# Second norm's statistics on ScalarE, small root steps off GpSimd, and silu of z in half unit 4

**Profile.** How to read it: one execution, slowest core, us unless ns; L and a number is a source line. 1 busy time by engine, 2 the same in 40 slices (tenths; PEclk the granted TensorE clock), 3 DMA queues, 4 the chain that set the end, 5 groups by cost and what they waited for, 6 DMA issues and landing times. The chain is left out here.

```text
span 2678.6 us, 35269 instructions
## 1 busy us (share of the span) xinstructions
PE 2491.4 (93%) x10676; PEld 1523.5 (57%) x10677; DVE 2042.0 (76%) x2163; ACT 1465.2 (55%) x2940; POOL 1944.1 (73%) x944
## 2 busy tenths in 40 slices
PE   4799999999999999999999999987499999999998
PEld 2234444444444444444444444433499999999998
DVE  0599999999999999999999999999333333333333
ACT  2676767767677676776767767764122222222222
POOL 1598999999999999999999999998322222222222
PEclk9899999999999999999999999998699999999999
DMA  1321414224142241422414224131622223222322
GB/s 43 143 95 63 151 39 151 104 74 152 41 150 106 71 152 42 151 104 71 152 42 152 104 69 151 41 142 65 203 47 47 47 47 48 47 47 46 47 46 33
DMA packets 125319, 236.06 MB, mean 88 GB/s; under 512 B 46289, under 2 KB 93426, under 8 KB 108834
## 3 DMA queue, kind: packets, MB, share of 16 engines
q1 hardware_dynamic: 98198, 200.42, 22.1%
q0 software_dynamic: 25984, 34.36, 7.5%
q10 hardware_dynamic: 1036, 0.09, 0.0%
HBM read 182.09 MB, written 53.65 MB: 88 GB/s over the span
## 5 line engine op out<-in xcount | busy, mean ns | idle before, releaser
L564 POOL TENSOR_TENSOR arena<-u,arena 128x2048 f32<-128x2048 f32 x255 | 1156.0, 4534 | 29.4 <-DVE psum L1108 24.7
L1108 DVE TENSOR_TENSOR_SCAN psum<-psum,arena 128x1024 f32<-128x1024 f32 x416 | 950.9, 2286 | 76.0 <-ACT psum L861 73.3
L1548 PE MATMUL psum<-hc,ident 128*128 128x512 f32 x1664 | 812.1, 611 | 65.0 <-DVE hc L1142 64.8
L861 ACT ACTIVATE psum<-delta,a_neg 128x508 f32<-128x508 f32 x1024 | 654.7, 671 | 0.0
L668 POOL DMA_INDIRECT out_dram<-hres,tok_id x135 | 210.2, 1557 | 548.2 <-ACT hres L1040 500.8
L1548 PEld LDWEIGHTS psum<-hc,ident 128*128 128x128 f32 x1664 | 307.3, 194 | 458.2 <-issue 326.9
L1142 DVE TENSOR_TENSOR hc<-psum,arena 128x1024 f32<-128x1024 f32 x416 | 507.6, 1220 | 9.1
L1408 DVE TENSOR_TENSOR z<-psum,xn 128x512 f32<-128x512 f32 x135 | 93.3, 691 | 432.7 <-issue 320.7
L855 ACT ACTIVATE psum<-zeros 128x8 f32<-128x8 f32 x512 | 89.5, 175 | 367.2 <-DVE hc L1142 329.5
L1040 ACT ACTIVATE hres<-psum,tok_w 128x256 f32<-128x256 f32 x135 | 64.1, 475 | 400.4 <-PE psum L1718 385.5
L1501 PE MATMUL psum<-xi,diag_cw 128*128 128x512 f32 x512 | 253.8, 620 | 31.3 <-ACT xi L752 31.3
(11 more groups left out here) (199 smaller groups left out, 2760.8 us busy)
## 6 DMA issues: line engine op xcount, KB each, us to landing
arena<-ssm_rows SPq DMA_DIRECT2D x128, 1024.0 KB, 5.8
delta<-expert_rows SPq DMA_DIRECT2D x135, 129.0 KB, 2.0
h_saved_rows<-hnew SPq DMA_DIRECT2D x16, 512.0 KB, 6.8
hres<-h_saved_rows SPq DMA_DIRECT2D x16, 512.0 KB, 3.5
out_dram<-h SPq DMA_DIRECT2D x16, 512.0 KB, 2.9
draw<-ssm_rows SPq DMA_DIRECT2D x16, 256.0 KB, 3.3
arena<-in_L_ffn_wg_dram SPq DMA_DIRECT2D x8, 512.0 KB, 9.9
arena<-in_L_ffn_wi_dram SPq DMA_DIRECT2D x8, 512.0 KB, 10.4
```

Source lines behind the costliest of these rows:

```text
L564: pool.tensor_tensor(dBx[k % 2], rep, b_rep[:, q * QN:(q + 1) * QN, :], ALU.mult).then_inc(dbx_ready, 1)
L861: last = nc.scalar.activation(o, d, ACT.Exp, scale=a_neg[:, c, n:n + 1])
L1108: nc.vector.tensor_tensor_scan(out_, h, src, 0.0, ALU.mult, ALU.add).then_inc(scan_done, 1)
L1548: last = nc.tensor.matmul(yacc[c % 2], ident[:, :], state[:, i, :], start=False, stop=(nth_sum[k] == LAST_SUM[c] and i == 1))
```

**Starting point.**

| what | value |
|---|---|
| time, median of 3 runs | 2680.59 us (2679.85 to 2681.95) |
| the profiled execution | 2680.39 us, span 2678.6 us |
| busy share: PE, DVE, POOL, ACT | 93%, 76%, 73%, 55% |
| second norm on DVE: BATCH_NORM_STATS2 x64, BATCH_NORM_AGGREGATE x64 | 22.3 us, 5.9 us |
| the power on POOL, two norms, x16 each | 16.5 us and 16.7 us |
| scans (x416) into PSUM on DVE | 950.9 us, mean 2286 ns |
| exponentials on ACT, x1024 | 654.7 us, mean 671 ns |

**Computes.**

```python
h = embed(x)                                   # (64, 128, 256): 64 batches of 128 tokens
xz = layernorm(h) @ W_in                       # 256 -> 2 * 512
xi, z = split(xz)
xc = silu(causal_conv4(xi) + conv_b)
delta_raw, B, C = split(xc @ W_xproj)          # 1, 16, 16
delta = softplus(delta_raw * w_dt + b_dt)
s[t] = exp(delta[t] * A) * s[t-1] + delta[t] * B[t] * xc[t]      # 512 channels x 16 states
y = (sum_n C[t] * s[t] + xc * D) * silu(z)
h = h + y @ W_out
n = layernorm(h)                               # the second norm
gates, experts = top2(softmax(n @ w_gate))
h = h + sum over the 2 experts of gate * ((silu(n @ wg[e]) * (n @ wi[e])) @ wo[e])
```

**Patch.** The statistics of the second norm are made as those of the first: ScalarE sums each row (`sum2`), centres and squares with an accumulator (`square2`), and makes variance plus epsilon; GpSimd keeps only the power, and ScalarE multiplies the mean by it (`shifts`). The last step keeps VectorE's statistics. The token number and the weight of a scattered row are set by ScalarE, the number as a float. The second residual sum moves from k = 10 to k = 7, with its projection from 7 to 6. `silu_z` moves from k = 10 to 4, with one copy of xnt between it and the table load behind it; two `softplus_relu` move from k = 5 and 8 to 1 and 10.

```diff
-            def rsqrt1(g):
-                pool.wait_ge(stat1, g + 1)
-                pool.tensor_scalar(veps[:, 0, :], squares[:, :], 1.0 / C, EPS, ALU.mult, ALU.add).then_inc(pow_step[0], 1)
...
-                pool.tensor_tensor(rstd[:, 0, :], veps[:, 0, :], half[:, :], ALU.pow).then_inc(pow_step[0], 1)
...
-                pool.tensor_tensor(shift[:, 0, :], negm[:, 0, :], rstd[:, 0, :], ALU.mult).then_inc(pow1, 1)
-            def rsqrt2(g):
...
+            def inverse_root(g, which, ready):
+                pool.wait_ge(ready, g + 1)
+                pool.tensor_tensor(rstd[:, which, :], veps[:, which, :], half[:, :], ALU.pow).then_inc(root_ready[which], 1)
...
-                        if k == 2:
-                            first_row(g - 2)
...
+            def variance(g, which, ready):
+                actq.wait_ge(squared[which], g + 1)
+                nc.scalar.activation(veps[:, which, :], squares[:, which, :], ACT.Copy, scale=1.0 / C, bias=EPS)\
+                    .then_inc(ready, 1)
+            def sum2(g, part):
+                actq.wait_ge(h2_ready, 2 * g + part + 1)
+                if part == 0:
+                    actq.wait_ge(xnt_full, NK * min(g + 3, G))
+                    actq.wait_ge(sum_done, HU * g + nth_sum[26] + 1)
+                    ahead(actq, l_full, g)
+                for b in (2 * part, 2 * part + 1):
+                    last = nc.scalar.activation(xn[:, b, :], h2[:, b, :], ACT.Identity, accum_out=total[:, 1, b:b + 1])
+                last.then_inc(summed2, 1)
+            def square2(g, part):
+                pair = slice(2 * part, 2 * part + 2)
+                actq.wait_ge(summed2, 2 * g + part + 1)
+                nc.scalar.activation(negm[:, 1, pair], total[:, 1, pair], ACT.Copy, scale=-1.0 / C).then_inc(centred2, 1)
+                actq.wait_ge(centred2, 2 * g + part + 1)
+                for b in (2 * part, 2 * part + 1):
+                    last = nc.scalar.activation(xn[:, b, :], h2[:, b, :], ACT.Square, bias=negm[:, 1, b:b + 1],
+                                                accum_out=squares[:, 1, b:b + 1])
+                if part == 1:
+                    last.then_inc(squared[1], 1)
+                    variance(g, 1, stat2)
+            def shifts(g, which, done):
+                actq.wait_ge(root_ready[which], g + 1)
+                for b in range(GB):
+                    last = nc.scalar.activation(shift[:, which, b:b + 1], negm[:, which, b:b + 1], ACT.Copy,
+                                                scale=rstd[:, which, b:b + 1])
+                last.then_inc(done, 1)
...
+                    if not last and k == 1:
+                        shifts(g + 1, 0, pow1)
...
-                        if k in (5, 6):
-                            evac_xnt(g + 1, k - 5)
+                        if k == 6:
+                            evac_xnt(g + 1, 1)
...
-                    if k == 10:
+                    if k == 4:
                         silu_z(g)
+                        if not last:
+                            evac_xnt(g + 1, 0)
+                        load_exp_and_ln()
                     if not first:
-                        if k == 5:
-                            softplus_relu(g, 2)
-                        if k == 8:
-                            softplus_relu(g, 3)
+                        if k in (1, 10):
+                            softplus_relu(g, 2 if k == 1 else 3)
+                        if k in (6, 8):
+                            sum2(g - 1, (k - 6) // 2)
+                        if k in (7, 9):
+                            square2(g - 1, (k - 7) // 2)
+                        if k == 13:
+                            shifts(g - 1, 1, pow2)
...
+                    if not first and k == 31:
+                        first_row(g - 1)
...
                         if k == 4:
                             residual(g - 1, 0)
-                        if k == 10:
+                        if k == 7:
                             residual(g - 1, 1)
...
-                        if k == 10:
-                            stats2(g - 1)
-                        if k == 11:
-                            aggregate(g - 1, 1, stat2)
...
-                    if k in (2, 3, 5, 7) and not first:
-                        project_out(g - 1, (0, 0, 1, 1)[(2, 3, 5, 7).index(k)], (2, 3, 5, 7).index(k) % 2)
+                    if k in (2, 3, 5, 6) and not first:
+                        project_out(g - 1, (0, 0, 1, 1)[(2, 3, 5, 6).index(k)], (2, 3, 5, 6).index(k) % 2)
```

More of the change, by code:

```diff
@@ L120, in audio_tower @@
         xn2t = xn[:, :, :].rearrange("p (k b) c -> p k (b c)", k=NK)
[L121 to L124, removed]
+        stat = sb("stat", [P, GB, 6])
+        mv = sb("mv", [P, GB, 2])
+        total = sb("total", [P, 2, GB])
+        squares = sb("squares", [P, 2, GB])
         veps = sb("veps", [P, 2, GB])
@@ L222, in audio_tower @@
         hres_loaded = sem("hres_loaded")
-        stat_step = [sem(f"stat_step{i}") for i in range(2)]
+        last_stats = sem("last_stats")
+        last_means = sem("last_means")
         centred = sem("centred")
+        summed2 = sem("summed2")
+        centred2 = sem("centred2")
         stat1 = sem("stat1")
         stat2 = sem("stat2")
-        pow_step = [sem(f"pow_step{i}") for i in range(2)]
+        squared = [sem(f"squared{i}") for i in range(2)]
+        root_ready = [sem(f"root_ready{i}") for i in range(2)]
         pow1 = sem("pow1")
@@ L283, in audio_tower @@
         first_set = sem("first_set")
-        tok_step = sem("tok_step")
         dv = sem("dv")
@@ L514, in _ @@
             pool.memset(ones_bf[:, :], 1.0).then_inc(s_const, 1)
-            def rsqrt1(g):
-                pool.wait_ge(stat1, g + 1)
-                pool.tensor_scalar(veps[:, 0, :], squares[:, :], 1.0 / C, EPS, ALU.mult, ALU.add).then_inc(pow_step[0], 1)
-                pool.wait_ge(pow_step[0], 2 * g + 1)
-                pool.tensor_tensor(rstd[:, 0, :], veps[:, 0, :], half[:, :], ALU.pow).then_inc(pow_step[0], 1)
-                pool.wait_ge(pow_step[0], 2 * g + 2)
-                pool.tensor_tensor(shift[:, 0, :], negm[:, 0, :], rstd[:, 0, :], ALU.mult).then_inc(pow1, 1)
-            def rsqrt2(g):
[L527 to L533, removed]
+            def inverse_root(g, which, ready):
+                pool.wait_ge(ready, g + 1)
+                pool.tensor_tensor(rstd[:, which, :], veps[:, which, :], half[:, :], ALU.pow).then_inc(root_ready[which], 1)
             def add_delta(g, c):
@@ L564, in make_dbx @@
                 pool.tensor_tensor(dBx[k % 2], rep, b_rep[:, q * QN:(q + 1) * QN, :], ALU.mult).then_inc(dbx_ready, 1)
[L566 to L575, removed]
             def second_row(g):
@@ L594, in scatter @@
                     pool.wait_ge((first_set, second_set)[k], g + 1)
+                    pool.wait_ge(slot_ready, g + 1)
                 for b in (b0, b0 + 1):
@@ L605, in step @@
                     if k == 1 and not last:
-                        rsqrt1(g + 1)
+                        inverse_root(g + 1, 0, stat1)
                     if k in (3 if first else 0, 6, 11):
@@ L620, in step @@
                     if k == 7 and not first:
-                        rsqrt2(g - 1)
+                        inverse_root(g - 1, 1, stat2)
                     if k in (8, 9, 10, 12, 13, 14):
@@ L629, in scatter_last @@
                 weight = einv[:, :].rearrange("p (b a) -> p b a", a=1)
-                pool.tensor_copy(row2[:, :, C:C + 1].bitcast(I32), tokf[:, :].rearrange("p (b a) -> p b a", a=1))\
-                    .then_inc(last_set, 1)
+                pool.tensor_scalar(row2[:, :, C:C + 1], tokf[:, :].rearrange("p (b a) -> p b a", a=1), float(g * GT), 1.0,
+                                   ALU.add, ALU.mult).then_inc(last_set, 1)
                 pool.tensor_copy(row2[:, :, C + 1:C + 2], weight).then_inc(last_set, 1)
@@ L634, in scatter_last @@
                 pool.wait_ge(second_exp, g + 1)
-                pool.tensor_copy(row[:, :, C:C + 1].bitcast(I32), tokf[:, :].rearrange("p (b a) -> p b a", a=1))\
-                    .then_inc(last_set, 1)
+                pool.tensor_scalar(row[:, :, C:C + 1], tokf[:, :].rearrange("p (b a) -> p b a", a=1), float(g * GT), 1.0,
+                                   ALU.add, ALU.mult).then_inc(last_set, 1)
                 pool.tensor_tensor(row[:, :, C + 1:C + 2], weight, esecond[:, :].rearrange("p (b a) -> p b a", a=1),
@@ L647, in tail @@
             def tail(g):
-                first_row(g - 1)
                 scatter(g - 1, 0, 0)
                 scatter(g - 1, 0, 2)
-                rsqrt2(g)
+                inverse_root(g, 1, stat2)
                 second_row(g - 1)
@@ L657, in _ @@
             pool.wait_ge(s_const, 9)
-            rsqrt1(0)
+            inverse_root(0, 0, stat1)
             steps(step, tail)
@@ L708, in evac_h @@
                     last = nc.scalar.activation(hnew[:, b, :], bank_a[:, (b % 2) * C:(b % 2 + 1) * C], ACT.Identity,
```

(41 more changed lines are left out.)

**Effect.** The kernel now needs 0.96% less time.

The kernel after takes 2655.36 us (2654.45 to 2655.78) against 2680.9 us before (2679.85 to 2681.95): a ratio of 0.9904, 95% interval 0.9884 to 0.9923, or 25.5 us less. One execution of the kernel after, of 3743.84 us with a mean granted clock of 0.653, is left out: the others have 0.985 to 0.987. The profiled execution took 2654.45 us, its span is 2652.6 us, 26.0 us less than before.

The account below looks back on a forecast made before the run. VectorE, busy 108.83 of 112.0 us, paces the loop. Terms -1.6 - 1.6 + 0.6 = -2.6 us a step, taken as -1.9 for GpSimd's small margins, times 15 is about -28 us: 2652 us, between 2638 and 2672.

Parts of the forecast that it names:

- Removing VectorE's statistics gives 1.6 us a step: VectorE's queue, hardly a gap: removing four statistics instructions (1.39 us) and four aggregates (0.37) gives back about 1.6 us a step.
- GpSimd's lighter queue keeps it from becoming the limit: GpSimd loses six or seven operations of 0.2 us, about 1.9 us a step with waits, so is not at once the limit.
- The slack that the prediction gave GpSimd before the change: GpSimd has only about 1.1 us of waits and sheds 1.9, so it allows some 2.8 us a step.
- Silu's move takes away a wait of VectorE of 1.63 us in half unit 24: TensorE's 2.07 us wait behind silu in half unit 10 delays ScalarE, then VectorE; counted as -1.6 us a step.
- Silu's new place costs 0.6 us in half unit 6: Silu's 4.5 us in half unit 4 puts exponentials at about 1008.2, scan at 1007.54: new wait, some 0.6 us a step.
- the 0.7 taken off for GpSimd: GpSimd's margins before the late scans are small, so -1.9 us a step was taken in place of the summed -2.6.
- The strongest other side, ScalarE too full: Half units 1, 4 to 9: exponentials over 1.5 us late; costs 3 us a step against 2 saved, about 2695 us; slower 0.05.

**Why the prediction was right, and where a step of it was not.**

**What made the time.** The kernel spends 1.67 ms in a loop of steps, each a scan cut into 32 half units. These steps went from 112.0 us (nine of 15) and 110.56 us (six) to 109.6 us each, 28.4 us over the loop. Two things did it. First, TensorE's granted clock no longer falls to 1.2 GHz for 3.4 us behind a wait in half unit 11. Silu of z in half unit 10 had kept ScalarE from the copy of x, and TensorE waited 2.07 us for it. In nine of the 13 steps in the middle of the loop its clock then fell, and such a step is 1.44 us longer, 13 us in all. With silu left where it was and two useless products filling that gap the kernel took 2669.1 us against 2680.4. Second, VectorE lost the second norm's statistics and GpSimd its small steps: two queues of nearly the same length, which both became shorter. Together this gives about 1.6 us a step, of which 0.5 us went to silu's new place in half unit 4.

**The parts do not add.** With silu moved alone the kernel took 2677.4 us, 3 us less than before and not clear of the noise; with the statistics and small steps alone, silu left in half unit 10, it took 2688.7 us, 8 us more; together 25.5 us less. With silu in half unit 4 but VectorE's statistics put back it took 2678.6 us. With small operations put back on GpSimd instead it took 2681.1 us, but these were 2.8 us a step where the change had removed about 2. Without silu's move the kernel is 33 us slower than the one after, without VectorE's lighter queue 23 us, nearly the whole gain or more; for what the change took off GpSimd it is an estimated 1.1 us a step, 17 us.

**Removing VectorE's statistics gives 1.6 us a step: right.** The step with them back in the kernel after is 111.15 us, without them 109.6. But it holds only with silu moved: with silu in half unit 10 VectorE had less to do and waited more for exponentials, 0.62 us in half unit 12 and 1.22 us in half unit 24, so that even a step at full clock took 110.72 us.

**GpSimd's lighter queue keeps it from becoming the limit: right.** With 2.8 us of small operations back on it the step was 1.9 us longer, and VectorE's waits for it went from 0.7 to 3.1 us a step. The slack that the prediction gave GpSimd before the change, 1.1 us of waits, was that of a long step. In a short one GpSimd waited neither for VectorE nor for ScalarE: there its queue was already the limit, at 110.56 us. (The slack and the 1.9 us that it sheds also make 3.0 us, not the "some 2.8" of the prediction, and the operations are eight, not six or seven; neither entered the sum.)

**Silu's move takes away a wait of VectorE of 1.63 us in half unit 24: the step that failed, in cause and size.** The prediction let TensorE's wait of 2.07 us pass through a full TensorE to ScalarE and VectorE, in every step, and put 1.6 us on it. The trace of before has the 2.07 us in every step (2.26 in the first), but the 1.63 us only where the clock fell; where it did not, VectorE waits 0.36 and 0.19 us for GpSimd instead. The path is real: ScalarE's copy ahead of these exponentials waits for TensorE, and they start 37.1 us after the step's half unit 12 in a long step (at 1067.89 us) and 35.4 us after it in a short one (at 1178.19 us).

```profile
1067.30 0.59 ACT L700 ACTIVATE hres<-psum 45x512 f32<-45x512 f32 x1 [1.56 <-PE psum L1449]
```

But what came down it in the kernel before was the time lost at half clock; the wait alone made nothing late, as GpSimd's products, in a queue just as long, were ready last. The term was 1.44 us in nine steps of 15, 0.86 us a step on average, not 1.6. One long step had been read, and taken for all.

**Silu's new place costs 0.6 us in half unit 6: right,** 0.49 us in the trace.

**The sum.** The prediction's terms gave -2.6 us and it took -1.9 for the small margins of GpSimd; the loop gave 28.4 / 15 = 1.9. By the terms as measured: -1.57 + 0.49 + 0.15 (longer waits for GpSimd) - 0.86 = -1.8. So the close agreement is in part luck: the term for the 1.63 us was 0.7 too large, and the 0.7 taken off for GpSimd, where 0.15 showed, made up for most of it. Not foreseen were 3.9 us before the first step's half unit 12. The first scan comes 2.0 us later (97.77 against 95.77 us): it starts at 97.7 to 98.0 us in the four kernels with the statistics on ScalarE and at 94.4 to 96.1 in the three without, one trace each. And silu in the first step makes VectorE wait 2.85 us. These took the 2652 forecast to the 2655 measured; the rest of that stretch was not followed up.

**The strongest other side, ScalarE too full,** did not come about: its 6 us more of work lie in gaps, and silu's 0.49 us is VectorE's only new wait for it. The Trainium skill, in "ScalarE: Activation LUTs", section "What ACT_TABLE_LOAD costs", has about 1283 ns for a table load and about 1380 ns of drain with it. The load of 1.28 us agrees; the drain does not show: silu starts 1.29 us after the start of its load (992.39 against 991.10 us), and the measurement decides.

**What to carry to other kernels.**

Where several in-order queues are nearly full and hand work to each other at fixed places, a change that lightens one of them gives nothing, or less than nothing, while another has the same length or a long operation elsewhere had been hidden behind the work removed. Lighten all of the equal queues and move the long operation, and test the parts apart. Before a wait is priced, compare the lengths of many steps: two lengths of the same step say that something besides the instructions differs, here TensorE's clock.

**What the runs showed of the hardware that was not expected.**

A wait of TensorE of 2.07 us in an otherwise full stretch was followed by half clock for 3.4 us in nine of the 13 steps in the middle of the loop, and not in the other four, with the same instructions. At a wait of 2.26 us, in the kernel with the statistics moved and silu left in place, it was 12 of 13; at 0.35 us, with the gap filled, none. In the half-clock stretch four convolution records took 2.75 us and the next sums 2.86 us, in place of 1.88 us each. Other executions of the kernel before had mean clocks of 0.976 to 0.982, and the shortest of 17, 2674.3 us, had 0.982, while all of those at 0.976 took 2680 us or more; so the nine of one trace are not a fixed number. The Trainium skill, in "TensorE: Matmul & The Clock Gate", section "HAM oscillation — how this bites in real kernels", tells of a kernel whose recurring wait lowers the clock in each pass of its loop; this trace agrees that a recurring wait does so again and again, though not in each pass. The price in time was 1.44 us a step, and two extra products of 0.86 us each, run in the gap, took it away. It is a price of the place, not of the low clock as such: with the small operations back on GpSimd the clock fell for 3.4 us behind a wait of 1.98 us elsewhere, in four steps of the middle, and these were as long as the others (111.4 to 111.5 us).
